# Perceiver block on one core: the V products of the attention in bursts of four key tiles, with keys, maxima, context halves and remainders at other steps

## The chip, the cores and the metric

The program runs on one core of a Trainium2 chip. The metric is the device time of one execution in microseconds (us). The five engines of the core take their instructions in order, each from its own queue, and wait for one another through semaphores: TensorE (PE, its weight loads are shown as PEld), VectorE (DVE), ScalarE (ACT), GpSimd (POOL) and SyncE (SP, which here only issues DMAs).

## What is computed

Two batches of 512 query tokens (512 channels) attend to 8192 context tokens (384 channels) with 16 heads of 32 channels; a Mamba layer, a feed-forward layer and a quantised feed-forward layer with low-rank terms follow. The change touches the attention alone:

```python
q = (x @ Wq + bq).reshape(B, N, NUM_HEADS, HEAD_DIM)
k = (y @ Wk + bk).reshape(B, M, NUM_HEADS, HEAD_DIM)
v = (y @ Wv + bv).reshape(B, M, NUM_HEADS, HEAD_DIM)
scores = jnp.einsum('bnhd,bmhd->bhnm', q, k) * scale
attn = jax.nn.softmax(scores, axis=-1)
out = jnp.einsum('bhnm,bmhd->bnhd', attn, v).reshape(B, N, IMAGE_DIM)
```

The softmax runs over chunks of keys with a running maximum, a running sum and a rescaled output.

## The kernel before

**Tiling.** The keys come in chunks of 1024, eight per batch, 16 in all. A chunk is worked through in four head groups of four heads: 64 groups g. A group has eight key tiles of 128 keys, and a tile has four units, one per head: 32 units a group, 2048 in all. PE's main loop has one step i per unit. "Local step" below is i modulo 32.

**What a step does on PE, in this order.** (1) One A product (line 1830): scores with the queries on the rows, 41 units ahead of the S product of the step, only to find the row maxima; DVE reduces each with a maximum (line 1056). (2) One S product (line 1856) for unit i+2: the scores with keys on the rows, the maximum subtracted through two more rows; ACT exponentiates it into `pf` (line 1538). (3) At certain steps a transpose: M (line 1834) of a group's maxima, T (line 1838) of a group's finished output, D (line 1842) of the denominators. (4) At certain steps a burst (line 1900): V products (line 1869) of whole key tiles, probabilities against V, in which four heads use four column strips of PE side by side; now and then also the sums of the denominators (line 1886). (5) A piece of the side work: the keys K (line 1806, 9 products a unit) and values V (line 1813, 18 products a unit) of a group two or three ahead. Side units come in the order K0, V0, K1, V1; each is spread over seven steps of eight, and the eighth step has no side piece.

**Banks.** The eight PSUM banks are all taken: two for A and the transposes in turn, three for S, one for denominators, one for the output of the V products, and a single one for the side work. So the first piece of a side unit waits until the unit before it has been copied out: for V by one copy on ACT (line 1524), for K by a copy on ACT (KH, line 1518) and then a remainder on DVE (KL, line 1041). ACT takes a V out after the exponential of its step, and a K before it:

```python
if side and side[0] == "K":
    take_side(side)
if i + SB_AHEAD < UNITS:
    probabilities(i + SB_AHEAD)
if side and side[0] == "V":
    take_side(side)
```

**Where bursts stand.** `BURST` is 2: a burst of two tiles at every eighth step, local steps 0, 8, 16 and 24. With `SIDE_EARLY` 13, side units end at local steps 7 (K), 15 (V), 23 (K) and 31 (V), so that each end is followed by one step's A and S and then by a burst.

**The other engines.** Per group, POOL adds the probability tiles for the denominator (line 903; the last tile by an accumulating DMA, line 909, whose landing the sums on PE wait for), keeps the running maximum, rescales the output, and for a new chunk makes the low halves of the context, `cTl` (line 867). ACT makes the high halves, `cTh` (line 1495, three copies a half). DVE also takes a group's maximum (line 1082), and adds T's output (line 1071). SP stacks keys for the score products and loads context.

**What sets the order.** Tables and constants at the top (`A_AHEAD`, `M_STEP`, `SIDE_EARLY`, `HIGH_AT`, `LOW_AT`, `BURST`, `SUM_BURST`); each engine walks the same steps and asks them what is due. No scheduler moves anything later.

Of the kernel before, what the change touches and what calls it, by code (L numbers as in the profile page):

```python
# [16 lines left out]
NB = 2  # L17
# [9 lines left out]
HG = P // HD  # L27
NG = NH // HG
CH = 1024
NCH = SEQ // CH  # L30
MT = CH // P
# [28 lines left out]
NGT = NB * NGB  # L60
UPG = HG * MT
UNITS = NGT * UPG
A_UNITS = NT * BLK
A_AHEAD = UPG + 9
WORK_BANKS = 2
S_BANK = 2
S_BANKS = 3
# [1 line left out]
O_BANK = 6  # L69
SIDE_BANK = 7  # L70
SB_AHEAD = 2
M_STEP = UPG - 6
T_LAG = UPG + 15
D_LAG = 17

# [1 line left out]
SIDE_AHEAD = 2  # L77
SIDE_SPAN = UPG // len(SIDE_UNITS)
SIDE_STEPS = SIDE_SPAN - 1
SIDE_EARLY = 13  # L80
TERMS = 3 * KC
VM = 2
PIECES = {"K": TERMS, "V": VM * TERMS}
# [2 lines left out]
KS = 3  # L86


HIGH_AT = {34: 0, 58: 1}


LOW_GROUP = 1
LOW_AT = {0: 0, 4: 1}
P_SLOTS = 6
BURST = 2
BURSTS = NGT * MT // BURST
ADDS = MT - 2
KEEP_ADD = 3
LAST_SUMMED = 4
LAST_ADDS = LAST_SUMMED - 1  # L100
SUM_BURST = MT // BURST + 2
SHRINK_STEP = UPG - 3
STEPS = (NGT - 1) * UPG + T_LAG + D_LAG + 1
ATTENDED = UNITS - UPG + T_LAG - UPG + 2
TURNED = UNITS + BURST * HG + 2


def lead_in():

    side = [(kind, g, i) for kind, g in (("K", 0), ("K", 1), ("V", 0), ("V", 1)) for i in range(2)] + [("K", 2, 0)]  # L110
    a = [("A", n) for n in range(A_AHEAD + SB_AHEAD)]
    first = HG * A_UNITS + 4
# [23 lines left out]
def work_at(i):  # L136

    u, items = i + SB_AHEAD, []
    if u + A_AHEAD < NGT * HG * A_UNITS:
        items.append(("A", u + A_AHEAD))  # L140
    if u % UPG == M_STEP and u // UPG + 1 < NGT:
        items.append(("M", u // UPG + 1))
# [8 lines left out]
def side_at(i):  # L151

    n, r = divmod(i + SB_AHEAD + SIDE_EARLY, SIDE_SPAN)
    g, n = divmod(n, len(SIDE_UNITS))
# [10 lines left out]
def high_at(i):  # L165

    u = i + SB_AHEAD
    c, half = u // (NG * UPG) + 1, HIGH_AT.get(u % (NG * UPG))
    return [(c, half, f) for f in range(KC)] if half is not None and c < NB * NCH else []


def low_at(g, n):

    c = g // NG + 1
    if g % NG == LOW_GROUP and n in LOW_AT and c < NB * NCH:
        return c, LOW_AT[n]
    return None


LEAD_SIDE, LEAD_WORK, LEAD_IN = lead_in()  # L180
LEAD_PIECES = ("V", SIDE_AHEAD, 0), range(PIECES["V"])
WORK_POS, SIDE_POS = {}, {}
for _x in LEAD_WORK + [x for i in range(STEPS) for x in work_at(i)]:
    WORK_POS[_x] = len(WORK_POS)
# [7 lines left out]
def side_bank(x):  # L192

    n = SIDE_POS[x]
    return (O_BANK, SIDE_BANK)[n % 2] if n < len(LEAD_SIDE) else SIDE_BANK
# [84 lines left out]
K = 1024  # L280


def emit(nc, t_in, out):
    with ExitStack() as ctx:
        def sem(name):
            return ctx.enter_context(nc.semaphore(name))

        def sb(name, shape, dt=F32, c=ctx):
            return c.enter_context(nc.sbuf_tensor(name, shape, dt))
# [68 lines left out]
        s_pv = sem("s_pv")  # L358
# [77 lines left out]
        V = sb("V", [P, 2, MT, 2 * HG * HD], c=att)  # L436
# [150 lines left out]
        def side_count(x):  # L587

            return SIDE_POS[x] + 1
# [9 lines left out]
        def keys_stacked(eng, g):  # L599

            for j in range(HG):
                head_stacked(eng, g, j)
# [319 lines left out]
        def _(dve):  # L922
# [187 lines left out]
            for i in range(STEPS):  # L1110
                if i == ATTENDED:
                    dve.wait_ge(s_sb, UPG * (NGT - 1))
                    attended(0)
                if i == TURNED:
                    dve.wait_ge(s_side, side_count(("V", NGT - 1, 1)))
# [358 lines left out]
        def _(act):  # L1474
# [36 lines left out]
            def take_side(x):  # L1511

                act.wait_ge(s_side, side_count(x))
                src = ps[:, side_bank(x), :]
                if x[0] == "K":
                    if x[1] > 0:
                        keys_stacked(act, x[1] - 1)
                    act.activation(KH[:, x[2] * 512:(x[2] + 1) * 512], src, ACT.Identity,
                                   bias=col("bk", x[1] % NG)).then_inc(s_kvh, 1)
                else:  # L1520
                    pair, q = x[1] // 2, x[1] % 2 * 2 + x[2]
                    if q == 0 and pair >= 2:
                        act.wait_ge(s_pv, MT * (2 * pair - 2))
                    act.copy(V[:, pair % 2, q * VM:(q + 1) * VM, :].rearrange("p m d -> p (m d)"), src  # L1524
                             ).then_inc(s_vfree, 1)

            def probabilities(u):

                act.wait_ge(s_sb, (u + 1))
                tile, j = divmod(u, HG)  # L1530
                if j == 0 and tile >= P_SLOTS:
                    of, r = divmod(tile - P_SLOTS, MT)
                    act.wait_ge(s_pv, of * MT + (r + 1))
                    if r < MT - 1:
                        act.wait_ge(s_sum, of * ADDS + max(r, 1))
                    else:
                        act.wait_ge(s_tail, 16 * (of + 1))
                act.activation(pf[:, tile % P_SLOTS, j * NTOK:(j + 1) * NTOK], ps[:, S_BANK + u % S_BANKS, :],  # L1538
                               ACT.Exp, scale=SCALE).then_inc(s_exp, 1)
# [29 lines left out]
            act.wait_ge(s_qsave, 32)  # L1569
            for u in range(SB_AHEAD):  # L1570
                probabilities(u)
            for i in range(STEPS):
                side = side_ends(i - 1)
                if side and side[0] == "K":
# [5 lines that stand above are left out]
                for part in high_at(i):  # L1580
                    high_context(*part)
                if i % UPG == 1 and 1 <= i // UPG <= NGT:
                    take_out(i // UPG - 1)
                if i % (NG * UPG) == BURST * HG * (SUM_BURST - MT // BURST + 1) + 1 and i // (NG * UPG) > 0:
                    take_sums(i // (NG * UPG) - 1)
                if i % UPG == SHRINK_STEP and i // UPG + 1 < NGT:
                    shrink(i // UPG + 1)
# [138 lines left out]
            for j in range(PAIRS):  # L1726
                b, i = divmod(j, S_ALL)
                q, e = divmod(i, KD)
# [4 lines left out]
                for s in range(S_STEP):  # L1733
                    n = S_STEP * q + s
# [24 lines left out]
        def _(pe):  # L1759
# [26 lines left out]
            def fill_side(x, pieces):  # L1786

                dst = ps[:, side_bank(x), :]
                g, i = x[1] % NG, x[2]
                if pieces[0] == 0:  # L1790
                    if BEFORE_IN_BANK[x]:
                        side_freed(pe, BEFORE_IN_BANK[x])
                    if x in LEAD_SIDE:
                        pe.wait_ge(s_wlo, 2 if x[0] == "V" else 1)
                    if x[0] == "K" and x[1] > SIDE_AHEAD:
                        pe.wait_ge(s_wkg, (x[1] - SIDE_AHEAD) * 16)
                for n in pieces:
                    m, n = divmod(n, TERMS)
                    f, term = divmod(n, 3)
                    if x[0] == "K":  # L1800
                        if term == 0:
                            context_split(pe, x, f)
                        w = [a[:, f, g * P:(g + 1) * P] if x[1] <= SIDE_AHEAD else Wkg[:, n, f, :]
                             for n, a in enumerate((Wkh, Wkl))]
                        half = slice(i * CH // 2, (i + 1) * CH // 2)
                        last = pe.matmul(dst, w[term == 2], (cTh, cTl)[term == 1][:, f, half], start=(n == 0),  # L1806
                                         stop=(n == TERMS - 1))
                    else:
                        if m == 0 and n == 0:
                            context_split(pe, x, KC - 1)  # L1810
                        t = VM * (x[1] % 2 * 2 + i) + m
                        pair = slice(g // 2 * 2 * P, (g // 2 + 1) * 2 * P)
                        last = pe.matmul(dst[:, m * 2 * P:(m + 1) * 2 * P],  # L1813
                                         (cTh, cTl)[term == 2][:, f, t * P:(t + 1) * P],
                                         (Wvh, Wvl)[term == 1][:, f, pair], start=(n == 0), stop=(n == TERMS - 1))
                if last_piece(x, pieces):
                    last.then_inc(s_side, 1)
# [82 lines left out]
            def burst(n):  # L1900

                if n < BURSTS:
                    for tile in range(BURST * n, BURST * (n + 1)):
                        values(tile)
                g, rest = divmod(n - SUM_BURST, MT // BURST)
                if g >= 0 and rest == 0:
                    sums(g)
                if n == BURSTS - 1:
                    sums(NGT - 1)
                    last_sums()  # L1910
# [29 lines left out]
            pe.wait_ge(s_ones, KS - 1)  # L1940
            for u in range(SB_AHEAD):
                scores(u)
            fill_side(*LEAD_PIECES)
            for i in range(STEPS):
                if i == TURNED:
                    side_freed(pe, ("V", NGT - 1, 1))
# [279 lines left out]
```

## Time and profile before

| | us |
|---|---|
| median of three timed runs (lowest, highest) | 3017.91 (3015.51, 3019.12) |
| the profiled execution's own time | 3017.56 |
| its span | 3015.8 |
| PE busy in the span | 2925.9 (97%) |
| POOL, DVE, ACT busy | 2021.3 (67%), 2221.0 (74%), 1682.4 (56%) |
| granted TensorE clock, mean share of full speed | 0.989 |

The attention fills about the first 2220 us; the rest of the span is the three layers behind it, which the change does not touch. In the slices of the span PE shows 9 tenths or more in nearly all of the attention, POOL too, DVE 7 and ACT 6. A busy PE is not PE at its peak: products are pipelined, and a product of 512 columns that is shown as 0.40 us starts 0.23 us after the one before it. So PE's work is read from the distances between starts. Times in the rows are from the start of the span.

### The profile page before, as it was taken

Reading aid. Unit: us, or ns where it says so; the run is one execution under the profiler, and the core shown is the slowest. Engines: PE = TensorE matmul, PEld = TensorE weight load, DVE = VectorE, ACT = ScalarE, POOL = GpSimd, SP = SyncE. Lnnn points to the kernel's source line nnn. Section 1 sums busy time; section 2 is a strip of 40 time slices with the busy share of each in tenths; the row PEclk is TensorE's granted clock in tenths of the full one; section 3 lists DMA queues with packets and bytes.
Section 4 is the critical chain, followed back from the end, with each engine's and each line's share of the span. In section 5 each row is a group of like instructions: output and inputs, shape, how many; then the busy total and the mean of one; then the engine's idle time right before and its main releaser. Section 6 shows DMA issues by size and latency. Waiting matters only on the chain.

```text
span 3015.8 us, 40161 instructions
## 1 busy us (share of the span) xinstructions
PE 2925.9 (97%) x14712; PEld 1807.5 (60%) x14712; DVE 2221.0 (74%) x3304; ACT 1682.4 (56%) x2920; POOL 2021.3 (67%) x745
## 2 busy tenths in 40 slices
PE   7999999999999999999999999999999887899999
PEld 4666666666666666666666666666544332444487
DVE  7777777777777777777777777777745999986653
ACT  2567666666666666666666666666631565321021
POOL 1699999999999998999999999999930000000000
PEclk9999999999999999999999999999999999999999
DMA  6534544454444455443454345344350112214100
GB/s 168 138 82 103 119 104 92 101 123 92 102 98 116 101 121 133 112 109 81 110 113 103 92 106 125 85 102 105 66 201 29 42 42 98 84 56 169 70 15 18
DMA packets 108887, 296.12 MB, mean 98 GB/s; under 512 B 23762, under 2 KB 28882, under 8 KB 99122
## 3 DMA queue, kind: packets, MB, share of 16 engines
q1 hardware_dynamic: 99044, 226.71, 27.0%
q0 software_dynamic: 9072, 66.06, 11.7%
q8 instruction: 118, 1.93, 0.3%
q10 hardware_dynamic: 576, 0.79, 0.1%
q14 instruction: 77, 0.63, 0.1%
HBM read 114.46 MB, written 8.06 MB: 41 GB/s over the span
## 4 chain that ended last, share of the span: by engine, by line
PE 90%; DVE 6%; ACT 2%; issue 1%; DMA 1%; POOL 0%; SPq 0%; ACTq 0%; DVEq 0%; POOLq 0%
PE ps L1830 17%; PE ps L1869 16%; PE ps L1856 16%; PE ps L1782 9%; PE ps L1813 9%; PE ps L1806 9%; PE ps L2079 4%; PE ps L2043 4%; PE ps L2059 2%; PE ps L1886 2%; DVE bx L1316 1%; PE ps L1838 1%; DVE bx L1262 1%; PE ps L2071 1%; ACT V L1524 1%
## 5 line engine op out<-in xcount | busy, mean ns | idle before, releaser
L1056 DVE TENSOR_REDUCE pm<-ps 128x1 f32<-128x512 f32 x2048 | 1413.7, 692 | 518.3 <-PE ps L1830 445.9
L1538 ACT ACTIVATE pf<-ps 128x512 f32<-128x512 f32 x2048 | 1218.1, 600 | 660.9 <-PE ps L1856 573.2
L903 POOL TENSOR_TENSOR psum<-psum,pf 128x2048 f32<-128x2048 f32 x317 | 1455.6, 4592 | 21.9 <-ACT pf L1538 4.5
L1830 PE MATMUL ps<-ks,qs 96*128 96x512 f32 x2048 | 843.7, 412 | 4.5 <-DVE xqT L987 2.2
L1856 PE MATMUL ps<-qs,ks 98*128 98x512 f32 x2048 | 813.0, 398 | 3.1 <-ACT pf L1538 3.0
L1830 PEld LDWEIGHTS ps<-ks,qs 96*128 96x128 f32 x2048 | 386.9, 189 | 256.0 <-issue 197.9
L1869 PE MATMUL ps<-pf,V 128*32 128x512 f32 x4096 | 495.3, 601 | 0.0
L1856 PEld LDWEIGHTS ps<-qs,ks 98*128 98x128 f32 x2048 | 390.5, 191 | 53.7 <-ACT pf L1538 11.5
L918 POOL PARTITION_ALL_REDUCE qstat<-qstat x2 | 0.7, 365 | 606.2 <-DVE qstat L1352 606.2
L903 POOL TENSOR_TENSOR psum<-pf 128x2048 f32<-128x2048 f32 x64 | 307.8, 4810 | 35.8 <-ACT pf L1538 35.8
L1806 PE MATMUL ps<-cTh,Wkg 128*128 128x512 f32 x732 | 292.6, 400 | 2.7
L1869 PEld LDWEIGHTS ps<-pf,V 128*32 128x32 f32 x4096 | 107.1, 109 | 245.6 <-issue 197.9
L1813 PE MATMUL ps<-Wvh,cTh 128*128 128x256 f32 x768 | 223.7, 291 | 0.0
L1813 PE MATMUL ps<-Wvh,cTl 128*128 128x256 f32 x768 | 218.3, 284 | 0.0
L1813 PE MATMUL ps<-Wvl,cTh 128*128 128x256 f32 x768 | 218.3, 284 | 0.0
L2059 PE MATMUL ps<-bx,ident 128*128 128x512 f32 x256 | 133.5, 650 | 54.5 <-DVE bx L1322 54.5
L1806 PEld LDWEIGHTS ps<-cTh,Wkg 128*128 128x128 f32 x732 | 139.1, 190 | 46.7 <-ACT V L1524 16.0
L1813 PEld LDWEIGHTS ps<-Wvl,cTh 128*128 128x128 f32 x768 | 146.4, 191 | 26.8 <-issue 1.5
L1813 PEld LDWEIGHTS ps<-Wvh,cTh 128*128 128x128 f32 x768 | 146.1, 190 | 26.3 <-issue 1.2
L1813 PEld LDWEIGHTS ps<-Wvh,cTl 128*128 128x128 f32 x768 | 146.0, 190 | 22.4 <-issue 1.0
L1316 DVE TENSOR_TENSOR_SCAN bx<-dA,bx 128x512 f32<-128x512 f32 x128 | 149.3, 1208 | 1.5 <-ACT dA L1735 1.4
L1806 PE MATMUL ps<-cTl,Wkg 128*128 128x512 f32 x366 | 144.7, 395 | 0.0
(223 smaller groups left out, 2994.9 us busy)
## 6 DMA issues: line engine op xcount, KB each, us to landing
ks<-KH SPq DMA_DIRECT2D x512, 128.0 KB, 3.2
psum<-pf POOLq DMA_DIRECT2D x63, 1024.0 KB, 8.0
ks<-KL SPq DMA_DIRECT2D x256, 128.0 KB, 3.1
cT<-in_ctxT SPq DMA_DIRECT2D x32, 768.0 KB, 4.7
Wkg<-wk_rows SPq DMA_DIRECT2D x61, 384.0 KB, 4.4
BC<-bc_rows SPq DMA_DIRECT2D x32, 512.0 KB, 4.8
ring<-in_ffn_w SPq DMA_DIRECT2D x16, 1024.0 KB, 7.9
wA<-in_W_fcT SPq DMA_DIRECT2D x4, 1024.0 KB, 11.5
```

The source lines that it names most:

```text
L903: pool.tensor_tensor(acc, before, pf[:, tile % P_SLOTS, :], ALU.add).then_inc(s_sum, 1)
L1056: dve.tensor_reduce(pm[:, of % 2, n // BLK, n % BLK:n % BLK + 1], src, AX.X, ALU.max).then_inc(s_wfree, 1)
L1316: last = dve.tensor_tensor_scan(bx[:, slot, s, :], dA[:, slot, s, :], bx[:, slot, s, :], 0.0, ALU.mult, ALU.add)
L1538: act.activation(pf[:, tile % P_SLOTS, j * NTOK:(j + 1) * NTOK], ps[:, S_BANK + u % S_BANKS, :], ACT.Exp, scale=SCALE).then_inc(s_exp, 1)
L1782: last = pe.matmul(bank(w)[0:m, 0:rhs.free_size()], lhsT, rhs, start=(i == 0), stop=(i == len(pairs) - 1))
L1806: last = pe.matmul(dst, w[term == 2], (cTh, cTl)[term == 1][:, f, half], start=(n == 0), stop=(n == TERMS - 1))
L1813: last = pe.matmul(dst[:, m * 2 * P:(m + 1) * 2 * P], (cTh, cTl)[term == 2][:, f, t * P:(t + 1) * P], (Wvh, Wvl)[term == 1][:, f, pair], s ...
L1830: last = pe.matmul(dst, qs[0:3 * HD, h, t * P:(t + 1) * P], ks[0:3 * HD, keys_of(of, j), i * 512:(i + 1) * 512], start=True, stop=True)
L1856: pe.matmul(ps[:, S_BANK + u % S_BANKS, :], ks[0:SROWS, keys_of(g, j), m * P:(m + 1) * P], qs[0:SROWS, h, :], start=True, stop=True).then_ ...
L1869: last = pe.matmul(ps[j * HD:(j + 1) * HD, O_BANK, :], V[:, g // 2 % 2, m, at:at + HD], pf[:, tile % P_SLOTS, j * NTOK:(j + 1) * NTOK], st ...
L2043: last = pe.matmul(bank(x), hid(k)[:, t * P:(t + 1) * P], w[:, k % PIECE, :], start=(k == 0), stop=(k == F2 // P - 1))
L2059: last = pe.matmul(bank(w), ident[:], bx[:, j % S_SLOTS, s, :], start=(q == 0 and s == 0), stop=(q == S_PER - 1 and s == S_STEP - 1))
```

## The change

A burst takes four tiles at every sixteenth step, local steps 0 and 16. Side units start eight steps earlier (`SIDE_EARLY` 21): V now ends at local steps 7 and 23, K at 15 and 31. One more K unit and six more A products are done ahead of the loop (`LEAD_PIECES`, `A_AHEAD`). The maxima are transposed at local step 16 instead of 24, the high half 0 of the context is made at ACT's local step 24 of a chunk's first group (before: step 0 of the second) and half 1 at step 16 of the second (before: 24); the low halves are made on POOL in a chunk's first and second group, one each (before: both in the second). The copy of a V unit waits for the V products of the tiles that it overwrites, not for the whole group. The sums of a group are done in the burst at local step 16 of the next, before at 24.

```diff
-A_AHEAD = UPG + 9
+A_AHEAD = UPG + 15
...
-M_STEP = UPG - 6
+M_STEP = UPG - 14
...
-SIDE_EARLY = 13
+SIDE_EARLY = 21
...
-HIGH_AT = {34: 0, 58: 1}
-LOW_GROUP = 1
-LOW_AT = {0: 0, 4: 1}
+HIGH_AT = {26: 0, 50: 1}
+LOW_AT = {(0, 5): 0, (1, 2): 1}
...
-BURST = 2
+BURST = 4
...
-SUM_BURST = MT // BURST + 2
+SUM_BURST = MT // BURST
...
-LEAD_PIECES = ("V", SIDE_AHEAD, 0), range(PIECES["V"])
+LEAD_PIECES = [(x, range(PIECES[x[0]])) for x in (("V", SIDE_AHEAD, 0), ("K", SIDE_AHEAD, 1))]
...
-                    if q == 0 and pair >= 2:
-                        act.wait_ge(s_pv, MT * (2 * pair - 2))
+                    if pair >= 2:
+                        act.wait_ge(s_pv, MT * (2 * pair - 3) + (q + 1) * VM)
                     act.copy(V[:, pair % 2, q * VM:(q + 1) * VM, :].rearrange("p m d -> p (m d)"), src
                              ).then_inc(s_vfree, 1)
...
+            take_side(LEAD_PIECES[0][0])
...
-                if g >= 0 and rest == 0:
+                if 0 <= g < NGT - 1 and rest == 0:
                     sums(g)
...
-            fill_side(*LEAD_PIECES)
+            for part in LEAD_PIECES:
+                fill_side(*part)
```

On PE, around the end of a V unit, from the last piece of V (line 1813, `Wvh,cTl`) to the first piece of the next K (line 1806, `Wkg`), the order before was:

```order
L1813 MATMUL ps<-Wvh,cTl 128x256
L1830 MATMUL ps<-ks,qs 128x512
L1856 MATMUL ps<-qs,ks 128x512
L1869 MATMUL ps<-pf,V 32x512 x8
L1830 MATMUL ps<-ks,qs 128x512
L1856 MATMUL ps<-qs,ks 128x512
L1806 MATMUL ps<-cTh,Wkg 128x512
```

and at the same place PE now has:

```order
L1813 MATMUL ps<-Wvh,cTl 128x256
L1830 MATMUL ps<-ks,qs 128x512
L1856 MATMUL ps<-qs,ks 128x512
L1830 MATMUL ps<-ks,qs 128x512
L1856 MATMUL ps<-qs,ks 128x512
L1806 MATMUL ps<-cTh,Wkg 128x512
```

The burst (line 1869) between the end of V and the next K is gone; two A and two S products are left there.

On ACT, over one group of the loop, the copy of V (line 1524), the copy of K (KH), the exponentials (`pf`) and the output copy (`ot`) stood so before:

```order
L1518 ACTIVATE KH<-ps,cols 128x512
L1538 ACTIVATE pf<-ps 128x512 x9
L1524 COPY V<-ps 128x512
L1538 ACTIVATE pf<-ps 128x512 x7
L1518 ACTIVATE KH<-ps,cols 128x512
L1538 ACTIVATE pf<-ps 128x512 x6
L1509 ACTIVATE al<-dm 128x16
L1538 ACTIVATE pf<-ps 128x512 x3
L1524 COPY V<-ps 128x512
L1538 ACTIVATE pf<-ps 128x512
L1544 COPY ot<-ps 128x512
```

and now, from the K copy of local step 0 on (the lines are one lower from here down):

```order
L1517 ACTIVATE KH<-ps,cols 128x512
L1537 ACTIVATE pf<-ps 128x512 x2
L1543 COPY ot<-ps 128x512
L1537 ACTIVATE pf<-ps 128x512 x7
L1523 COPY V<-ps 128x512
L1537 ACTIVATE pf<-ps 128x512 x7
L1517 ACTIVATE KH<-ps,cols 128x512
L1537 ACTIVATE pf<-ps 128x512 x9
L1523 COPY V<-ps 128x512
L1537 ACTIVATE pf<-ps 128x512 x5
L1508 ACTIVATE al<-dm 128x16
```

The V copy keeps its place behind the exponential of its own step, and K and V have changed places among the steps.

On DVE, around a group's maximum (`mn`), the adding of T's output (`Oacc`) and the turned maxima (`Th`, `Tl`), the order before was:

```order
L1041 SCALAR_TENSOR_TENSOR KL<-ps,cols,KH 128x512
L1056 TENSOR_REDUCE pm<-ps 128x1 x7
L1071 TENSOR_TENSOR Oacc<-Oacc,ps 128x16x32
L1056 TENSOR_REDUCE pm<-ps 128x1 x5
L1082 TENSOR_REDUCE mn<-pm 128x16
L1056 TENSOR_REDUCE pm<-ps 128x1 x4
L1062 CAST Th<-ps 16x128
L1064 TENSOR_TENSOR Tl<-ps,Th 16x128
```

and now it is:

```order
L1040 SCALAR_TENSOR_TENSOR KL<-ps,cols,KH 128x512
L1055 TENSOR_REDUCE pm<-ps 128x1 x14
L1081 TENSOR_REDUCE mn<-pm 128x16
L1055 TENSOR_REDUCE pm<-ps 128x1
L1070 TENSOR_TENSOR Oacc<-Oacc,ps 128x16x32
L1055 TENSOR_REDUCE pm<-ps 128x1
L1061 CAST Th<-ps 16x128
L1063 TENSOR_TENSOR Tl<-ps,Th 16x128
```

The maximum, T's output and the turned maxima, which were nine reductions apart, now stand within three steps of one another.

## Rows read from the trace of the kernel before

**Rows 1.** The page, chain that ended last: shares of the span by line.
```profile
PE ps L1830 17%; PE ps L1869 16%; PE ps L1856 16%; PE ps L1782 9%; PE ps L1813 9%; PE ps L1806 9%; PE ps L2079 4%; PE ps L2043 4%; PE ps L2059 2%; PE ps L1886 2%; DVE bx L1316 1%; PE ps L1838 1%; DVE bx L1262 1%; PE ps L2071 1%; ACT V L1524 1%
```
**Rows 2.** Stretches: us, busy PE, PEld, DVE, ACT, POOL, clock, DMA, GB/s.
```profile
1504.71:1638.50 133.79, 133.61 (x789) 88.28 (x792) 99.17 (x154) 89.81 (x160) 127.05 (x47) 1.00 0.45 104
```
**Rows 3.** Waits: engine, line <- waited for: us in total, times, longest.
```profile
PEld ps L1806 <- ACT V L1524: 17.3, 31, 1.3
```
**Rows 4.** Timeline (start us, duration us, engine, line): a burst, mid-attention.
```profile
1537.54 0.39 PE L1856 MATMUL ps<-qs,ks 98*128 98x512 f32 x1
...
1537.86 1.92 PE L1869 MATMUL ps<-pf,V 128*32 128x512 f32 x16
...
1539.72 0.50 PE L1830 MATMUL ps<-ks,qs 96*128 96x512 f32 x1
1540.05 0.40 PE L1856 MATMUL ps<-qs,ks 98*128 98x512 f32 x1
```
**Rows 5.** Timeline, PE: the last sums, 32 products of the V products' form.
```profile
2217.99 3.62 PE L1895 MATMUL ps<-pf,sel 128*32 128x512 f32 x32
2221.54 1.97 PE L1769 MATMUL ps<-ident,tn 128*128 128x128 f32 x16
```
**Rows 6.** Timeline: a V unit ends, the burst behind it.
```profile
1529.40 0.40 PE L1830 MATMUL ps<-ks,qs 96*128 96x512 f32 x1
1529.64 0.40 PE L1856 MATMUL ps<-qs,ks 98*128 98x512 f32 x1
...
1530.07 0.60 ACT L1538 ACTIVATE pf<-ps 128x512 f32<-128x512 f32 x1 [0.23 <-PE ps L1856]
1530.57 0.58 ACT L1524 COPY V<-ps 128x512 f32<-128x512 f32 x1
```
**Rows 7.** Timeline: K waits for a V copy that waited for a burst.
```profile
1565.13 0.59 ACT L1524 COPY V<-ps 128x512 f32<-128x512 f32 x1 [1.34 <-PE ps L1869]
1565.28 0.40 PE L1856 MATMUL ps<-qs,ks 98*128 98x512 f32 x1
...
1565.77 0.50 PE L1806 MATMUL ps<-cTh,Wkg 128*128 128x512 f32 x1
...
1566.11 0.40 PE L1830 MATMUL ps<-ks,qs 96*128 96x512 f32 x1
```
**Rows 8.** Timeline, start of the loop: K behind V without a burst.
```profile
94.49 0.79 PE L1806 MATMUL ps<-cTh,Wkh 128*128 128x512 f32 x1 [0.96 <-ACT V L1524]
95.08 0.63 PE L1830 MATMUL ps<-ks,qs 96*128 96x512 f32 x1
95.50 0.63 PE L1856 MATMUL ps<-qs,ks 98*128 98x512 f32 x1
```
**Rows 9.** Stretches, columns as in rows 2: no side work; after rows 8's wait.
```profile
2150.50:2155.20 4.70, 4.52 (x15) 1.98 (x13) 4.67 (x9) 3.96 (x7) 3.50 (x5) 1.00 0.00 2
...
94.40:97.70 3.30, 3.21 (x8) 2.54 (x9) 1.37 (x2) 1.39 (x4) 0.00 (x0) 0.51 0.95 260
```
**Rows 10.** Timeline: T on PE and DVE; a group's maximum on DVE.
```profile
1511.78 0.60 PE L1838 MATMUL ps<-ident,ot 128*128 128x128 f32 x4
...
1512.34 0.28 PE L1813 MATMUL ps<-Wvl,cTh 128*128 128x256 f32 x1
...
1512.42 0.69 DVE L1071 TENSOR_TENSOR Oacc<-Oacc,ps 128x512 f32<-128x512 f32 x1
...
1518.37 0.20 DVE L1082 TENSOR_REDUCE mn<-pm 128x16 f32<-128x48 f32 x1
...
1518.58 2.09 DVE L1056 TENSOR_REDUCE pm<-ps 128x1 f32<-128x512 f32 x3
```
**Rows 11.** Groups by line, ACT, 200 to 2100 us: high halves of the context.
```profile
L1495 ACT CAST cTh<-cT 128x512 fp32r<-128x512 f32 x84 | 46.7, 633 | 0.0
```
**Rows 12.** Timeline, POOL: the accumulating DMA of a group's last tile.
```profile
1535.24 0.89 POOL L909 DMA_DIRECT2D psum<-pf  x1 [0.45 <-DVE pm L1056]
```
**Rows 13.** The page, DMA issues: KB each, us from issue to landing.
```profile
psum<-pf POOLq DMA_DIRECT2D x63, 1024.0 KB, 8.0
```

More of the change, by code:

```diff
@@ L104 @@
 ATTENDED = UNITS - UPG + T_LAG - UPG + 2
-TURNED = UNITS + BURST * HG + 2
+TURNED = UNITS + 2 * HG + 2
 def lead_in():
@@ L174, in low_at @@
     c = g // NG + 1
-    if g % NG == LOW_GROUP and n in LOW_AT and c < NB * NCH:
-        return c, LOW_AT[n]
+    if (g % NG, n) in LOW_AT and c < NB * NCH:
+        return c, LOW_AT[g % NG, n]
     return None
 LEAD_SIDE, LEAD_WORK, LEAD_IN = lead_in()
-LEAD_PIECES = ("V", SIDE_AHEAD, 0), range(PIECES["V"])
+LEAD_PIECES = [(x, range(PIECES[x[0]])) for x in (("V", SIDE_AHEAD, 0), ("K", SIDE_AHEAD, 1))]
 WORK_POS, SIDE_POS = {}, {}
```

## The prediction

> **What bounds the kernel now.** I read the chain that ended last first: PE's products make up most of it, and one line of another engine's copying stands in the attention's part of it, ACT's copy of V, with 1% [rows 1]. Then the busy time of one chunk of four groups in the middle of the attention: in 133.79 us PE is busy 133.61, POOL 127.05, DVE 99.17, ACT 89.81, at a granted clock of 1.00 [rows 2]. A group thus takes 33.45 us, and PE sets it. What shortens PE's queue shortens the time, and a wait that PE takes lengthens it in full. POOL has 6.7 us a chunk to spare, DVE and ACT much more, but what they are late with counts where PE waits for it. The list of waits shows such a place: PE's weight load for K waits for the V copy, 31 times, 17.3 us in all [rows 3]. The single side bank is behind it. Last came the timeline at the places where the change acts.
>
> **Fewer bursts.** Around a burst of two tiles the S product starts at 1537.54, the V products at 1537.86, the next A at 1539.72 and the next S at 1540.05 [rows 4]. A follows S in 0.32 where products of one form follow in 0.24 (1529.40 to 1529.64 [rows 6]), and after the burst S follows A in 0.33: 0.08 + 0.09 lost on entry and behind. The 16 products hold 1.86 up to the next form. The 32 products of the last sums have the same form, and hold 3.55 (2217.99 to 2221.54) up to the next form [rows 5]; two bursts of 16 hold 3.72. So one burst of 32 in place of two of 16 saves 0.17 + 0.17 = 0.34; if the change of form at the end is not in the 3.55, some 0.1 less. I take 0.30. Bursts go from 256 to 128: 128 x 0.30 = **-38 us** (-46 to -30).
>
> **The V copy without a burst.** Before, each end of a side unit was followed by a burst, and the copying lay beside it. Now K ends have one, V ends have none: behind the last V product come A and S of the free step, A and S of the next, and the first K product, which needs the bank. Rows 6 give the time of the copy, since ACT's order there is the same: S starts at 1529.64, its exponential at 1530.07, the V copy at 1530.57, for 0.58, so to 1531.15. K starts 0.05 behind such a copy's end (1565.72 to 1565.77 [rows 7]). That is 1529.64 + 1.56. PE would be there after S, A and S, at three distances of 0.235: + 0.70. The wait is 0.86. Behind it A follows K in 0.34 (1565.77 to 1566.11), not 0.235, as the weights were not loaded ahead: 0.97 in all. Queued behind the waiting K are all of PE's next A and S products, and DVE and ACT wait for those. Nothing covers it, since PE has no other idle time that it could fall into [rows 2]. The one uncovered end in the trace of before, at the loop's start, has the same wait: 0.96 [rows 8]. V units from the first group's second to the last: V(2,1) to V(63,1), 123, and all but the last are followed by a K: 122 x 0.97 = **+118 us** (105 without the late weights, 131 with the 0.96 of rows 8 and 0.11 on top).
>
> **The finer wait of the V copy.** In the same rows the copy itself waited for the burst's end, and K for it: K at 1565.77 where S + 0.235 would be 1565.51, and A late by 0.10: 0.36. The copy's new condition names tiles whose burst lies eight steps or more back, so these go: 31 [rows 3] x 0.36 = **-11 us**.
>
> **Maxima beside T.** The maximum now falls on DVE at local step 14, T's output at 15, and the M transpose on PE at 16 needs the bank that T's output leaves. From the A of step 14 on: DVE starts 0.44 later, then one reduction 0.70, the maximum 0.21 (1518.37 to 1518.58), a reduction 0.70, T's output 0.69 [rows 10]: 2.74, with 0.05 to PE 2.79. PE needs ten A, S and K distances of 0.235 less one, and 0.44 for T (1511.78 to 1512.34, less one V of 0.12): 9 x 0.235 + 0.44 = 2.55 up to M. M waits about 0.25; 63 x 0.25 = **+16 us** (0 if DVE runs ahead, 22 with a late weight load). In exchange the new maximum's rows have 14 steps to arrive in place of 6; I saw no PE wait for them, so that is worth nothing.
>
> **High halves off the burst.** Three copies of 0.63 [rows 11], overlapping like the copies in rows 6 to some 1.6 us, now stand at ACT's local step 24 behind a V copy, once a chunk. The next exponential then ends about 3.7 us behind the S of that step, and the S product three units on needs its bank at 3.5: 0.15, and 0.1 for its weights. 15 x 0.25 = **+4 us** (0 to 9). The other half is made beside the burst of step 16, at no cost.
>
> **Low halves, sums, K and queues.** POOL does the same work in another order and has the room of rows 2, more of it in a longer group: 0. The sums stand one burst earlier and wait for the landing of POOL's DMA: issued at 1535.24, 5.6 us behind the S of local step 0 [rows 12, 6], landing 8.0 later [rows 13], so 13.6. They are wanted behind 4 us of burst, 15 steps with 7 of A and S, 4 of side work, 1 of waiting and another 3.5 of burst: about 20. K's two copies lie beside a burst that is twice as long. SP's loads have their old distances in steps or more: 0.
>
> **Start and end.** Six more A products ahead of the loop go at DVE's 0.70 each [rows 10]: 4.2; the K unit there moves PE's work only. At the end six steps lose an A of 0.235: -1.4. **+3 us** (0 to 6).
>
> **Sum.** 118 - 38 - 11 + 16 + 4 + 3 = +92. The profiled execution took 3017.56, 0.35 from the median: **3110 us**. With all low ends 105 - 46 - 11 = +48, 3066; with all high ends 131 - 30 - 8 + 22 + 9 + 6 = +130, 3148.
>
> **Rival 1: the V copy is hidden after all, and it gets faster.** Against it are rows 6 and 8; for it, that rows 8 come from the start of the loop, not from its middle, and that PE may be later than its distances say, so that the copy has ended. Then -38 - 11 + 16 + 4 + 3 = -26: 2992. It decides from a loss of (38 + 11 - 23) / 122 = 0.21 us per V unit downwards. POOL would allow it: a chunk of 133.8 - 3.5 still exceeds its 127.05.
>
> **Rival 2: the waits pull the clock down.** Behind rows 8's wait products start 0.42 apart (95.08 to 95.50), and the stretch of 3.30 us ran at a granted 0.51, so nearly all of it at the lower level of 1.2 GHz [rows 9]; half of it is lost, 1.6 us each time. 122 such would be 195 us more: 3305. Against it: from 2150.50 on, with no side work, PE issues 15 products in 4.70 us, where dense ones at 0.235 would take 3.5, so it idles a quarter, and keeps 1.00 [rows 9]. The new wait, with dense work on both sides, is no larger a share of what surrounds it. The Trainium skill has this rival as a rule ("TensorE: Matmul & The Clock Gate", section "A second HAM failure mode: psum-queue depth-cycling"): frequent short idles between groups of products, from cycling through PSUM banks, can make the clock swing between its levels. By that rule the time would be near 3305; rows 2, where K waits too now and then, show 1.00.
>
> **Rival 3: the sums wait for POOL's DMA.** If POOL ran 8 us later than in rows 12, with the low halves now in two groups, each later us would be PE's: 2 us a group are 126, 3236. The 6.7 us to spare in rows 2 speak against it.
>
> **Rival 4: gain and loss cancel.** A loss of 0.2 to 0.25 us per V unit would give no change; no row leads there.
>
> **How the numbers follow.** The forecast has 0.85, rival 1 0.08, rival 2 0.03, rival 3 0.02, rival 4 0.02. The range is that of the bounds, 3066 to 3148; the other cases lie outside it with 0.15. A measurement of this kernel can tell 0.2%, 6 us, from no change. Faster 0.08, same 0.02, slower 0.90.
>
> **What would show it.** In the profile after: ACT's V copy should rise from 1% of the chain to some 4%; K's weight load should wait for it some 120 times, with K 1.5 to 1.6 us behind the S of the free step; a chunk should take 139 to 140 us with PE at 1.00 of its clock; the V products' distance to the next A should be 3.5 to 3.7 for 32 products; M should start 0.2 to 0.3 late behind S. The forecast is wrong if K follows S in 0.7, or if the chunk is no longer than 134 us.

## The result and the profile after

The kernel after took **3128.5 us** (median of 4 runs, 3125.46 to 3131.83), the kernel before, run beside it, 3018.51 (4 runs, 3015.51 to 3020.67): a ratio of **1.0367, with a 95% interval of 1.0355 to 1.038**. It is slower by 110 us. The profiled execution took 3127.3, with a span of 3125.5.

The chain of the page after, by line, against [rows 1]:

```profile
PE ps L1869 13%; PE ps L1830 13%; PE ps L1856 13%; PE ps L1782 9%; PE ps L1806 8%; PE ps L1813 7%; SPq L659 6%; PE ps L2080 4%; PE ps L2044 4%; PE ps L2060 2%; DMA cT<-in_ctxT 2%; ACT V L1523 2%; PE ps L1886 1%; DVE bx L1315 1%; POOL psum L902 1%
```

PE's three products of the attention fell from 49 to 39%, ACT's copy of V rose from 1 to 2%, and of the new entries two are the largest: SP's queue at line 659, where the keys are stacked, with 6%, and the load of the context with 2%. (Lines of ACT, DVE, POOL and SP are one lower than before, those of PE in the attention the same.)

A chunk of four groups as a stretch, columns as in [rows 2]:

```profile
1501.91:1641.77 139.86, 132.99 (x783) 87.35 (x782) 97.46 (x153) 87.80 (x159) 126.18 (x47) 1.00 0.45 99
```

PE has as much to do as before and is idle for 6.9 us of it, where it was idle for 0.2. The granted clock stayed at 1.00.

The waits after, against [rows 3] (engine, line <- waited for: us in total, times, longest):

```profile
PEld ps L1806 <- ACT V L1523: 138.8, 123, 1.1
...
ACT KH L1517 <- DMA ks<-KH: 92.0, 33, 5.8
...
PE ps L1806 <- ACT V L1523: 85.8, 123, 0.7
...
DVE KL L1040 <- ACT KH L1517: 59.6, 29, 4.8
...
DVE Oacc L1074 <- PE ps L1842: 55.4, 15, 3.7
...
PEld ps L1813 <- DVE KL L1040: 22.0, 21, 1.8
...
PEld ps L1834 <- DVE Oacc L1070: 17.0, 61, 0.3
```

The first row is the wait that the prediction priced: 123 times, once ahead of the loop and once for each of the 122 V units in it that a K follows. The third row is the same wait as the products themselves show it: 0.70 each. Rows two and four to six belong together: their longest waits come once per chunk, mostly in its second group, and a smaller part of the loss, some 30 us, hangs on them. The last row, a wait of M's weights for T's output, is taken up at the end.

The timeline at the end of a V unit, against [rows 6, 7] (start, duration, engine, line, operation; in brackets the idle time before it and what ended it):

```profile
1511.56 0.40 PE L1856 MATMUL ps<-qs,ks 98*128 98x512 f32 x1
...
1512.00 0.60 ACT L1537 ACTIVATE pf<-ps 128x512 f32<-128x512 f32 x1 [0.23 <-PE ps L1856]
...
1512.49 0.58 ACT L1523 COPY V<-ps 128x512 f32<-128x512 f32 x1
...
1513.13 0.50 PE L1806 MATMUL ps<-cTh,Wkg 128*128 128x512 f32 x1 [0.69 <-ACT V L1523]
...
1513.47 0.39 PE L1830 MATMUL ps<-ks,qs 96*128 96x512 f32 x1
```

The first line is the S of the free step, the one without a side piece behind a unit's end. K starts 1.57 behind it, and the next A 0.34 behind K.

A burst of four, and behind it what the prediction had at no cost, in an ordinary group, against [rows 4]:

```profile
1501.90 0.68 ACT L1517 ACTIVATE KH<-ps,cols 128x512 fp32r<-128x512 f32 x1
1501.91 0.39 PE L1856 MATMUL ps<-qs,ks 98*128 98x512 f32 x1
...
1502.23 3.64 PE L1869 MATMUL ps<-pf,V 128*32 128x512 f32 x32
...
1502.71 0.74 DVE L1040 SCALAR_TENSOR_TENSOR KL<-ps,cols,KH 128x512 fp32r<-128x512 f32 x1
...
1503.48 0.52 SPq L659 DMA_DIRECT2D ks<-KH  x1
...
1505.80 0.50 PE L1830 MATMUL ps<-ks,qs 96*128 96x512 f32 x1
```

From the first V product to the next A it takes 3.57, for 32 products. KL, the low half of the keys, is made 0.48 behind the start of the burst and lies under it. The same place one group later, in the second group of the chunk:

```profile
1536.89 3.64 PE L1869 MATMUL ps<-pf,V 128*32 128x512 f32 x32
...
1540.46 0.66 PE L1842 MATMUL ps<-ident,dt_ 128*128 128x128 f32 x4
...
1541.16 0.28 DVE L1074 TENSOR_TENSOR Oacc<-Oacc,ps 128x64 f32<-128x64 f32 x1 [3.69 <-PE ps L1842]
...
1541.36 0.73 DVE L1040 SCALAR_TENSOR_TENSOR KL<-ps,cols,KH 128x512 fp32r<-128x512 f32 x1
...
1542.12 0.52 SPq L659 DMA_DIRECT2D ks<-KH  x1
...
1542.14 0.39 PE L1813 MATMUL ps<-Wvh,cTh 128*128 128x256 f32 x1 [0.55 <-DVE KL L1040]
...
1555.21 3.64 PE L1869 MATMUL ps<-pf,V 128*32 128x512 f32 x32
...
1555.52 0.58 SPq L626 DMA_DIRECT2D cT<-in_ctxT  x1
...
1559.50 0.69 ACT L1517 ACTIVATE KH<-ps,cols 128x512 fp32r<-128x512 f32 x1 [5.15 <-DMA ks<-KH]
```

Here the denominators are transposed (line 1842) behind the burst of step 0, once a chunk, and DVE has to add them up (line 1074). KL stands behind that addition in DVE's order, so it comes 4.47 behind the start of the burst instead of 0.48. PE's V piece waits for it at once. What is late then goes round: the stacking of the keys starts at 1542.12, 5.23 behind the start of the burst (in the ordinary group 1.25); it is still in SP's queue at step 16, so the context load goes out at 1555.52, and the next KH waits 5.15 for the stacking.

To see what each place costs I took the distances between the starts of successive S products, step by step, as means over groups 4 to 59 (groups count from 0; the group at the change of batch, group 33, is left out). The burst steps of before are 0, 8, 16 and 24; D falls into step 0 of the second group:

```
group of the chunk        step: 0    1    8    9   16   17   19   24   25  group
before, fourth               2.52 0.71 2.51 0.71 2.52 0.70 0.70 3.49 0.71  33.15
before, first                2.53 1.06 2.51 0.71 2.52 0.70 0.70 3.48 0.71  33.50
after,  fourth               4.23 0.70 0.47 1.67 5.21 0.71 0.71 0.47 1.67  34.45
after,  first                4.23 0.71 0.47 1.66 5.21 0.70 0.72 0.47 1.67  34.74
before, second               2.91 0.70 2.51 0.71 2.52 0.70 0.70 3.48 0.71  33.54
after,  second               4.62 1.53 0.47 1.67 5.21 0.97 1.25 0.47 1.67  36.60
```

Steps 9 and 25, behind the end of V, are 0.96 longer. Two bursts of two, with their steps, took 2.52 + 2.51 = 5.03, a burst of four and a plain step 4.23 + 0.47 = 4.70. And the second group of a chunk is 1.8 longer than the fourth beyond its D, which before was there too (36.60 - 34.45 - 0.39 = 1.76), at steps 1, 17 and 19 above all.

### The profile page after: what moved, and what is told of

Same layout as the page of the kernel before. It is cut to its first block, busy times and chain, and to the rows that moved or that the text cites. A ratio compares the mean times of both kernels' runs of the same rounds, so it can differ in the third digit from the quotient of the medians.

```text
span 3125.5 us, 40250 instructions
## 1 busy us (share of the span) xinstructions
PE 2933.5 (94%) x14712; PEld 1808.2 (58%) x14712; DVE 2208.6 (71%) x3304; ACT 1661.1 (53%) x2920; POOL 2020.8 (65%) x745
## 4 chain that ended last, share of the span: by engine, by line
PE 77%; DVE 6%; SPq 6%; ACT 4%; issue 3%; DMA 2%; POOL 1%; ACTq 0%; DVEq 0%; POOLq 0%
PE ps L1869 13%; PE ps L1830 13%; PE ps L1856 13%; PE ps L1782 9%; PE ps L1806 8%; PE ps L1813 7%; SPq L659 6%; PE ps L2080 4%; PE ps L2044 4%; PE ps L2060 2%; DMA cT<-in_ctxT 2%; ACT V L1523 2%; PE ps L1886 1%; DVE bx L1315 1%; POOL psum L902 1%
## 5 line engine op out<-in xcount | busy, mean ns | idle before, releaser
L1830 PE MATMUL ps<-ks,qs 96*128 96x512 f32 x2048 | 831.8, 406 | 7.5 <-DVE pm L1055 4.8
L1869 PE MATMUL ps<-pf,V 128*32 128x512 f32 x4096 | 470.5, 600 | 0.0
L1806 PE MATMUL ps<-cTh,Wkg 128*128 128x512 f32 x732 | 302.6, 413 | 85.1 <-ACT V L1523 85.1
L1869 PEld LDWEIGHTS ps<-pf,V 128*32 128x32 f32 x4096 | 120.6, 110 | 265.0 <-issue 230.0
L1806 PEld LDWEIGHTS ps<-cTh,Wkg 128*128 128x128 f32 x732 | 138.8, 190 | 161.3 <-ACT V L1523 138.0
L866 POOL TENSOR_TENSOR cTl<-cT,cTh 128x1536 fp32r<-128x1536 f32 x30 | 104.8, 3493 | 108.0 <-ACT cTh L1494 106.0
L1517 ACT ACTIVATE KH<-ps,cols 128x512 fp32r<-128x512 f32 x128 | 87.6, 685 | 137.6 <-DMA ks<-KH 92.0
## 6 DMA issues: line engine op xcount, KB each, us to landing
wA<-in_W_fcT SPq DMA_DIRECT2D x4, 1024.0 KB, 11.4
```

What stands on the lines that cost most here:

```text
L1830: last = pe.matmul(dst, qs[0:3 * HD, h, t * P:(t + 1) * P], ks[0:3 * HD, keys_of(of, j), i * 512:(i + 1) * 512], start=True, stop=True)
L1869: last = pe.matmul(ps[j * HD:(j + 1) * HD, O_BANK, :], V[:, g // 2 % 2, m, at:at + HD], pf[:, tile % P_SLOTS, j * NTOK:(j + 1) * NTOK], st ...
```

## The experiments

My theory after the result: two stalls, both of emptyings (the copies that free PE's side bank) that no burst covers. The first is the V copy in 122 units, as predicted; the second is KL behind the denominators' addition, once a chunk. The rivals: the burst of four itself costs, or the moves of the maxima and remainders cost, or the second group is only late because the group is long.

**V copy first.** From the change:

```diff
                 side = side_ends(i - 1)
-                if side and side[0] == "K":
+                if side:
                     take_side(side)
                 if i + SB_AHEAD < UNITS:
                     probabilities(i + SB_AHEAD)
-                if side and side[0] == "V":
-                    take_side(side)
```

> The changed kernel, but ACT copies a V unit out ahead of the exponential of its step, not behind it. Theory (the uncovered V copy makes the loss): the copy no longer waits for the S product of the free step, so it ends some 0.8 us earlier, K follows S in about 0.7 to 0.8 us instead of 1.57, and 122 waits lose about 0.85 each: 3128 - 104 = about 3024. Rival (the copy is late because ACT as a whole is late, or PE waits there for something else): less than a third of it comes back, 3095 or more.

Measured: 3060.42, ratio to before 1.014 (1.0126 to 1.0153): 68 us gained, not 104. In the timeline K now starts 0.73 behind the S of the free step (columns as above):

```profile
1465.87 0.40 PE L1854 MATMUL ps<-qs,ks 98*128 98x512 f32 x1
1465.97 0.58 ACT L1523 COPY V<-ps 128x512 f32<-128x512 f32 x1
...
1466.60 0.51 PE L1804 MATMUL ps<-cTh,Wkg 128*128 128x512 f32 x1
```

Steps 9 and 25 fell to 0.83 or 0.84 everywhere, which gives back 100 us in the sum over groups 1 to 61 (from 115 above before to 15). So the first stall is what it was taken for. The other 32 were lost elsewhere: the fourth group came down to 32.86, but the second stayed at 36.55, with 1.48 at step 17 and 2.05 at step 19; step 16 waits for the landing of POOL's DMA in some groups (17.2 us in 12 waits, after 0.3 in one), and step 27 of the first group is 1.26, since the high halves stand on ACT without a burst. A faster group leaves less room to what is late.

**Keys before the denominators.** From the change, DVE's order alone:

```diff
                 for x in work_at(i):
-                    empty(x)
+                    if x[0] != "D":
+                        empty(x)
                 if x_low and x_low[0] == "K":
                     low_keys(x_low)
+                for x in work_at(i):
+                    if x[0] == "D":
+                        empty(x)
```

> The changed kernel, but DVE takes the remainder of K (KL) at local step 0 ahead of adding the denominators (D). In the changed kernel a chunk's second group takes 36.9 us where the third and fourth take 34.45. Theory (one cause: D waits for the burst of four tiles, KL stands behind D, and with KL the stacking DMAs, the context load behind them on SP, the next K copy and the high half): the second group falls to about 34.6, 15 x 2.3 = 35 us less, about 3094. Rival (the context load is late by itself since the high half is made eight steps earlier): only the first V product's wait of 0.8 us in that group goes, 15 x 0.8 = 12, about 3116.

Measured: 3104.84, ratio 1.0291 (1.0277 to 1.0305): 24 us gained by exchanging two instructions once a chunk, midway between the theory's 35 and the rival's 12. KL lies under the burst again in the second group, and the stacking starts 1.25 behind it:

```profile
1525.41 3.64 PE L1873 MATMUL ps<-pf,V 128*32 128x512 f32 x32
...
1525.89 0.74 DVE L1040 SCALAR_TENSOR_TENSOR KL<-ps,cols,KH 128x512 fp32r<-128x512 f32 x1
...
1526.66 0.53 SPq L659 DMA_DIRECT2D ks<-KH  x1
...
1529.67 0.27 DVE L1074 TENSOR_TENSOR Oacc<-Oacc,ps 128x64 f32<-128x64 f32 x1 [3.04 <-PE ps L1846]
```

The second group takes 35.05, 0.6 more than the fourth, of which D is 0.39; step 1 is 0.70, step 17 0.82, step 19 0.73. That settles the second stall in the ordinary chunks: its cause is the place of KL behind the wait for the burst, and the long waits for the stacking, the next KH and the context load were its consequences. What the theory had left out is the group at the change of batch, which still takes 40.9 (before 33.5). There KL is done at 1243.65, and the trace shows what stands between it and the stacking in SP's queue:

```profile
1246.69 0.27 DVE L1074 TENSOR_TENSOR Oacc<-Oacc,ps 128x64 f32<-128x64 f32 x1 [3.04 <-PE ps L1846]
...
1246.99 0.33 SPq L650 DMA_DIRECT2D o_rows<-Oacc  x1
...
1247.84 0.93 SPq L659 DMA_DIRECT2D ks<-KH  x1
```

SP stores the first batch's output (line 650), and that waits for D; so the stacking still starts behind the burst, and the next KH waits 5.12 for it. That this order is what makes the group long is read from the trace; no experiment changed it.

**Both orders.** The two edits above together:

```diff
-                if side and side[0] == "K":
+                if side:
                     take_side(side)
...
-                if side and side[0] == "V":
-                    take_side(side)
...
-                    empty(x)
+                    if x[0] != "D":
+                        empty(x)
                 if x_low and x_low[0] == "K":
                     low_keys(x_low)
+                for x in work_at(i):
+                    if x[0] == "D":
+                        empty(x)
```

> The changed kernel with both orders mended: V copied ahead of the exponential, KL ahead of D. With the first alone ordinary groups took 32.8 us, but a chunk's second group rose to 36.8; with the second alone that group fell to within 0.5 of the others. Theory (KL behind D is what held the second group back, and the shorter groups only leave its DMA chain less time): second group 33.2 to 33.6, so 15 x 3.3 = 50 below the 3060 of the first alone, about 3005 to 3012, a little faster than the kernel before. Rival (with groups of 32.8 us the stacking DMAs themselves are too late for the next K copy, whatever DVE does): the second group stays above 35, 3030 or more.

Measured: 3017.4 (10 runs, 3012.73 to 3023.99), ratio 0.9998 (0.9989 to 1.0007): as fast as the kernel before, so two moves in the order of ACT and DVE take away the whole loss. It is 5 us above my range. Together they gave 111, more than the 68 and 24 apart, as the second group can now follow the others down: 33.35, with 1.48 and 2.05 gone from steps 17 and 19. The fourth group takes 32.82, 0.33 less than before, and shows what the change would give with little stalling. This is lost again in step 27 of the first group (1.26), in step 16 of the third (5.45 against 5.21), in the start, where the first S is 5.0 later, and in the group at the change of batch (37.9).

**Bursts of two with the moves.** The change without its longer bursts:

```diff
-BURST = 4
+BURST = 2
...
-SUM_BURST = MT // BURST
+SUM_BURST = MT // BURST + 1
```

> The changed kernel with bursts of two tiles again (the sums of a group stay at local step 16): all moves of keys, values, maxima, context and the finer wait, without the longer bursts. Every V end is then followed by a burst. Theory (the loss is the missing burst behind V, and D ahead of KL): no V wait, -11 for the finer wait, some 6 for the maxima beside T, 4 for the high half, 5 to 15 for KL behind D: 3020 to 3035. Rival (the moved tables themselves cost the time): 3080 or more.

Measured: 3073.38, ratio 1.0181 (1.0167 to 1.0195), which is neither theory's. Step 9 is 0.71 to 0.84, step 25 0.71: with a burst behind it the V copy costs next to nothing. So the first stall belongs to the missing burst and not to the move of V. But the second group takes 36.53 against 33.42 in the fourth, with 1.53 at step 1, 1.39 at step 17 and 1.78 at step 19: KL behind D comes from the move of K to step 31 alone, and costs more in a shorter group. The theory had 5 to 15 us for this; 36.53 - 33.42 - 0.39 = 2.72 in each second group makes some 35 to 40.

**Bursts of four without the moves.** The kernel before with the longer bursts alone:

```diff
-BURST = 2
+BURST = 4
...
-SUM_BURST = MT // BURST + 2
+SUM_BURST = MT // BURST
...
```

> The kernel before with bursts of four tiles and nothing else moved (only the sums' burst follows): K then ends at steps without a burst and V at those with one. Theory (any side unit that ends without a burst costs its copying in full; for K that is KH 0.68 ahead of the exponential, then KL 0.74 on DVE): V waits behind KL about 0.9 to 1.0 each, 122 to 125 times, +118; bursts -43; second groups as before: about 3095, some 30 below the change itself. Rival (K needs the bursts, so moving it there was worth its price): K's two copies without a burst cost 1.4 us or more each, 3145 or more.

Measured: 3128.95, ratio 1.0367 (1.0349 to 1.0384), the time of the whole change; 34 above the theory and 16 below the rival. Here V ends have their burst, and K ends have none. The list of waits, and the timeline at such an end:

```profile
PEld ps L1813 <- DVE KL L1041: 125.0, 123, 1.2
...
PE ps L1813 <- DVE KL L1041: 71.4, 123, 0.7
```

```profile
1506.39 0.68 ACT L1518 ACTIVATE KH<-ps,cols 128x512 fp32r<-128x512 f32 x1
1506.39 0.40 PE L1856 MATMUL ps<-qs,ks 98*128 98x512 f32 x1
...
1507.20 0.74 DVE L1041 SCALAR_TENSOR_TENSOR KL<-ps,cols,KH 128x512 fp32r<-128x512 f32 x1
...
1508.00 0.39 PE L1813 MATMUL ps<-Wvh,cTh 128*128 128x256 f32 x1 [0.75 <-DVE KL L1041]
```

The wait has changed its place, not its number: 123 K ends in place of 123 V ends. K needs two engines one after the other (KH on ACT, KL on DVE). Step 9 is 1.71, 1.0 more than before. At the other end step 25 has 1.39, 0.68 more, and the burst of step 16 and step 24 together, with M in it, take 5.09 + 1.28, which is 0.37 more than before where the longer burst alone would make it 0.33 less; there A also waits for a reduction on DVE, its weight load 98 times in the whole run against 34 before (67.3 us against 14.7). The halving of the bursts thus takes the cover from one of the two kinds of unit, whichever it is. The change chose V and paid 0.96 for each, and then KL once a chunk; without the moves K pays 1.0 and about 1.4, and this second price is what the theory had too low.

**The finer wait alone.** Before, with the change's condition for the V copy:

```diff
-                    if q == 0 and pair >= 2:
-                        act.wait_ge(s_pv, MT * (2 * pair - 2))
+                    if pair >= 2:
+                        act.wait_ge(s_pv, MT * (2 * pair - 3) + (q + 1) * VM)
```

> The kernel before, with the finer wait of the V copy alone (bursts of two, all tables as before). Theory: the 31 waits of K behind a V copy that waited for a whole burst go, at 0.36 us each: 11 us less, about 3007. Rival (PE only meets the next limit there, the copy's own end beside the burst): no change, 3018.

Measured: 3006.97 (5 runs, 3005.25 to 3007.78), ratio 0.9963 (0.995 to 0.9975): 10.5 us, at step 1 of the first and third groups (1.06 to 0.71). This term was right, and this part of the change alone is a gain.

**The finer wait and the V copy first, in the kernel before.** The edit of the first experiment, on top of the last one:

```diff
-                if side and side[0] == "K":
+                if side:
                     take_side(side)
...
-                if side and side[0] == "V":
-                    take_side(side)
```

> The kernel before with the finer wait for V's columns and, besides, the V copy ahead of the probabilities of its step. Theory (the order of V copy and probabilities costs only where no burst of V products lies beside it, and in the kernel before one always does): no gain where V is emptied; what may come is up to 0.1 us at each key part's weight load that waits for the copy, 123 of them, so 2995 to 3008 against 3007 for the finer wait alone. Rival (the copy behind the probabilities costs something in itself): the ratio to the kernel before falls to 0.98 or lower, as the same edit gave in the kernel of the change.

Measured: 3005.06 (5 runs, 3003.8 to 3005.41), ratio 0.9961 (0.9948 to 0.9975). Against the finer wait alone that is no difference that the intervals can tell. The same edit gave 68 us in the kernel of the change: the copy's place in ACT's order is worth something only where no burst lies beside it. Of all versions these two are the fastest, both faster than the kernels before and after.

**High half back to the second group.** Both orders, and the first context half made later:

```diff
-HIGH_AT = {26: 0, 50: 1}
+HIGH_AT = {34: 0, 50: 1}
-LOW_AT = {(0, 5): 0, (1, 2): 1}
+LOW_AT = {(1, 0): 0, (1, 2): 1}
```

> The two moves of order together (V copy ahead of the probabilities, low keys ahead of the emptying of D), and besides it the first context half's emptying taken from the first group's step 24, where ScalarE has no burst beside it, to the second group's step 2. Theory (every ScalarE or VectorE step that no burst covers costs its wait): the 1.26 and 1.04 of steps 27 and 28 of the first group go to 0.70 and 0.94, about 0.65 us in 15 chunks, so 3017 - 10 = about 3007 (3003 to 3012); the second group keeps 33.2 to 33.4 us since its step 2 lies just behind the burst of step 0. Rival (what was saved comes back in the second group, where VectorE's and SP's work on the keys already stands close): that group grows by 0.5 us or more, and the time stays at 3015 to 3025.

Measured: 3017.14 (11 runs, 3009.32 to 3024.41), ratio 1.0002 (0.9992 to 1.0013): the rival had the time right, and that the second group grows, but not by what. The profiled execution took 3009.32. In it step 27 of the first group fell to 0.71 and the group from 33.58 to 32.95; the second rose from 33.35 to 33.94, nearly all of it at step 9 (0.83 to 1.48). There K waits for POOL, which this edit lets make the low half later, and not for the work on the keys:

```profile
1469.46 3.81 POOL L866 TENSOR_TENSOR cTl<-cT,cTh 128x1536 fp32r<-128x1536 f32 x1
...
1473.41 0.47 PE L1808 MATMUL ps<-cTh,Wkg 128*128 128x512 f32 x1 [0.57 <-POOL cTl L866]
```

**Context before the last head's keys.** Both orders, and SP's second context load put between the stackings of a group, ahead of its last head:

```diff
-                    stack_keys(g + SIDE_AHEAD)
+                    stack_keys(g + SIDE_AHEAD, second_half if g % NG == 1 and more else None)
```

> As the run with both orders mended, and SP also issues the load of the second context half ahead of the last head's three stacking DMAs instead of behind them. Theory (that load is already early enough once KL is): no change against that run, within 5 us. Rival (the load behind the stacking DMAs still holds up the high half in groups of 32.8 us): 10 to 30 us faster than that run.

Measured: 3045.99 (3045.09 to 3056.07), ratio 1.0099 (1.0081 to 1.0116), slower than both orders alone by 29; neither side had that. In the profiled execution, which took 3056.07, the second group takes 35.77, with 2.20 at step 17: the last head's stacking now stands behind the context load, which itself waits for the end of a V unit, and KH waits 119.2 us for the stacking in 26 waits between 200 and 2200 us (57.8 in 20 with both orders alone). So the stacking is the more urgent of the two; whether the load was late as well this run can't tell.

## Why the prediction was right, and where not

The forecast was 3110, and slower; 3128.5 is inside the range. Its main step held, and one term of nothing was worth some 30 us. That the time still lies inside is in part luck: of the 16 for the maxima hardly anything came, and this makes up for nearly half of the term that was missing. By the steps of the trace:

- **The V copy without a burst, +118.** Right. 122 waits in the loop; K 1.57 behind S (1.56 worked out), A 0.34 behind K, 0.96 a unit (0.97). Steps 9 and 25 sum to +115 over groups 1 to 61, and moving the copy takes 100 of these away; with group 0 they sum to +117. The mean wait, 138.8 / 123 = 1.1, is as long as the longest; none was hidden (rival 1).
- **Fewer bursts, -38.** Right, a little more: 0.33 for each pair, 128 x 0.33 = -42. From the V products to the next A it was 3.57 (3.5 to 3.7).
- **The finer wait, -11.** Right: 31 x 0.35 by the table's step 1, -10.5 by itself.
- **Maxima beside T, +16.** Wrong in size: hardly anything. In the fourth group, which had no wait of V before, the bursts and the two V waits account for 1.92 - 0.66 = 1.26 of 1.30; 0.04 x 63 = 2.5 is left for the maxima and all other moves of products. The wait at M was there, but it hit the weight load alone, 0.28 in each of 61 groups (the last row of the waits above); M itself starts 0.24 behind S, its normal distance:

```profile
1516.24 1.39 DVE L1055 TENSOR_REDUCE pm<-ps 128x1 f32<-128x512 f32 x2 [0.24 <-PE ps L1830]
...
1516.51 0.40 PE L1830 MATMUL ps<-ks,qs 96*128 96x512 f32 x1
...
1517.44 0.40 PE L1856 MATMUL ps<-qs,ks 98*128 98x512 f32 x1
1517.66 0.20 DVE L1081 TENSOR_REDUCE mn<-pm 128x16 f32<-128x48 f32 x1
...
1517.68 0.65 PE L1838 MATMUL ps<-ident,ot 128*128 128x128 f32 x4
1517.78 0.68 DVE L1055 TENSOR_REDUCE pm<-ps 128x1 f32<-128x512 f32 x1
...
1518.38 0.69 DVE L1070 TENSOR_TENSOR Oacc<-Oacc,ps 128x512 f32<-128x512 f32 x1
...
1518.89 0.40 PE L1856 MATMUL ps<-qs,ks 98*128 98x512 f32 x1
...
1519.13 0.27 PE L1834 MATMUL ps<-ident,mn 128*16 128x128 f32 x1
```

  DVE's chain is the one that I had set, two reductions, the maximum and T's output, but it ends 2.56 behind the A of step 14 (1516.51 to 1519.07) where I had 2.74: the last two of the four are shown to start 0.08 before the one ahead of them ends, and I had added them end to end. PE for its part reached M 2.62 behind that A (1519.13), not 2.55.
- **High halves off the burst, +4.** Right in size in this kernel: the first group is 0.29 longer than the fourth, 15 x 0.29 = 4. It grows when the group gets faster (step 27 is 1.26 in two experiments).
- **Low halves, sums, K and queues, 0.** This is the step that failed. "K's two copies lie beside a burst that is twice as long" looked at the burst and not at what stands ahead of the second copy on its engine: in the second group DVE's addition for D, which itself waits for the end of that burst. The longer the cover, the later the copy. It cost 1.76 in each of 13 ordinary chunks and a little in the last, some 24 together; the group at the change of batch is longer by 7.8 (33.53 to 41.32), by 6.5 more than the fourth groups are, and there SP's store of the output stands ahead of the stacking as well. "SP's loads have their old distances in steps" held by the count of steps, but what they wait for came late. The sums did not wait, as worked out, though POOL's DMA took 9.8 us to land where it took 8.0 before [rows 13]:

```profile
psum<-pf POOLq DMA_DIRECT2D x63, 1024.0 KB, 9.8
```

- **Start and end, +3.** The first S is 4.4 later (93.21 against 88.82), and behind the last S there are 3.8 more, the last burst being longer: some 8.

The terms as measured sum to 117 - 42 - 11 + 2.5 + 4 + 24 + 6.5 + 8 = 109, against 109.7 in the span.

Rival 2, the clock, did not come. Across a V unit's end PE was busy for 2.04 of 2.73 us, and the granted clock of that stretch was 1.00, its upper level of 2.4 GHz (columns as in [rows 2]):

```profile
1510.74:1513.47 2.73, 2.04 (x11) 1.35 (x10) 2.04 (x4) 2.27 (x5) 2.73 (x1) 1.00 1.07 209
```

By the rule of the Trainium skill ("TensorE: Matmul & The Clock Gate", section "A second HAM failure mode: psum-queue depth-cycling") frequent short idles of PE between groups of products can make the clock swing. 123 idles of PE of 0.7 us did not do so here.

For the chain I had expected 4% of ACT's V copy and found 2%: the chain goes back along SP's stacking instead, which was the mark of the term that I had missed.

## What to carry to other kernels

A long burst on the bounding engine is cover for the work that empties its buffers: before bursts are merged, count the emptyings that end at each of them, and give those that lose their cover the first place in their engine's order. Where an emptying is moved beside a burst, read what stands ahead of it on its own engine; if that waits for the end of the burst, the burst is no cover but the wait itself. Here a stall once a chunk showed as a chain through a DMA queue with a small number of long waits, and took back part of what the first mend gave, so mend such a stall too before judging the others by their sum.

## What the runs showed of the hardware that was not expected

The accumulating DMA of 1 MB from POOL lands 9.8 us behind its issue in this kernel and 8.0 in the one before (medians), with the same bytes. It is not longer everywhere: by group of the chunk, first to fourth, the medians are 10.7, 11.4, 7.0 and 7.6 here, and 7.5, 7.5, 9.6 and 8.0 before. I did not find out why. Both versions with the orders mended vary more from run to run (3012.73 to 3023.99 in 10 runs, 3009.32 to 3024.41 in 11) than the kernel before (3011.86 to 3020.86 in 15 beside the second of them) and the finer wait alone (3005.25 to 3007.78, only 5 runs); in their traces the second group's length differs from chunk to chunk, from 33.2 to 35.1 in the second of them. What sets it going was not tried.
